# Projecting 10,000 graph nodes from raw rows, with the edge targets' second projection computed at the edges

**Profile.** How to read it: one execution, slowest core, us unless ns; L and a number is a source line. 1 busy time by engine, 2 the same in 40 slices (tenths; PEclk the granted TensorE clock), 3 DMA queues, 4 the chain that set the end, 5 groups by cost and what they waited for, 6 DMA issues and landing times.

```text
span 1843.7 us, 27480 instructions
## 1 busy us (share of the span) xinstructions
PE 1641.3 (89%) x8361; PEld 1266.5 (69%) x8361; DVE 1209.4 (66%) x2315; ACT 729.4 (40%) x1263; POOL 715.3 (39%) x741
## 2 busy tenths in 40 slices
PE   4899999999958667299999999399999999999997
PEld 3788888888844224188887777277777777777775
DVE  4655555555515566568787777567777777777775
ACT  3344445544413228000000000066666666566663
POOL 2211122222228850146555554534444444444432
PEclk9899999999979888788888888699999999999999
DMA  9344444444154442279989889576767667676420
GB/s 236 88 134 134 133 124 119 117 115 125 46 161 121 110 136 65 104 175 231 254 236 248 250 226 247 169 222 207 223 210 219 213 203 211 214 214 191 129 63 14
DMA packets 136558, 305.93 MB, mean 166 GB/s; under 512 B 78543, under 2 KB 80845, under 8 KB 129067
## 3 DMA queue, kind: packets, MB, share of 16 engines
q1 hardware_dynamic: 67001, 175.73, 36.1%
q0 software_dynamic: 66208, 108.34, 19.2%
q10 hardware_dynamic: 3234, 20.48, 3.6%
HBM read 219.78 MB, written 138.85 MB: 195 GB/s over the span
## 4 chain that ended last, share of the span: by engine, by line
PE 66%; DMA 18%; POOL 5%; DVE 4%; issue 3%; SPq 3%; ACT 1%; DVEq 0%; POOLq 0%; ACTq 0%
DMA rows_x<-cx 14%; PE psum L1845 12%; PE psum L1532 12%; PE psum L1534 11%; PE psum L1533 11%; PE psum L1813 6%; PE psum L1557 4%; PE psum L1550 3%; PE psum L1843 3%; POOL xls L620 2%; POOL td L624 2%; PE psum L1699 1%; SPq L424 1%; DMA node_table<-xld 1%; PE psum L1568 1%
## 5 line engine op out<-in xcount | busy, mean ns | idle before, releaser
L1845 PE MATMUL psum<-w_raw,gl 128*128 128x512 f32 x528 | 269.4, 592 | 0.0
L869 ACT ACTIVATE xt_hi<-psum 128x512 fp32r<-128x512 f32 x264 | 150.8, 597 | 239.8 <-PE psum L1813 239.8
L1459 DVE TENSOR_TENSOR xt_lo<-psum,xt_hi 128x512 fp32r<-128x512 f32 x264 | 176.3, 688 | 79.7 <-ACT xt_hi L869 79.6
L1472 DVE SCALAR_TENSOR_TENSOR xb<-psum,xb 128x512 f32<-128x512 f32 x264 | 176.1, 687 | 28.5 <-PE psum L1845 28.4
L1813 PEld LDWEIGHTS psum<-ident,xn 128*128 128x128 f32 x1056 | 126.5, 142 | 94.0 <-issue 68.5
L971 DVE TENSOR_TENSOR axt_lo<-psum,axt_hi 128x500 fp32r<-128x500 f32 x160 | 108.5, 678 | 108.3 <-ACT axt_hi L748 108.3
L863 ACT ACTIVATE xn<-xb 128x1024 f32<-128x1024 f32 x132 | 156.1, 1232 | 55.7 <-DMA xb<-rows_x,idx_in 55.7
L712 POOL DMA_INDIRECT out<-xb,idx_in x132 | 134.4, 1018 | 106.5 <-issue 60.0
L847 ACT ACTIVATE aggt_hi<-psum 128x500 fp32r<-128x500 f32 x40 | 21.6, 586 | 381.7 <-PE psum L1729 381.7
L1813 PE MATMUL psum<-ident,xn 128*128 128x128 f32 x1056 | 150.1, 275 | 25.1 <-ACT xn L863 24.5
L700 POOL DMA_INDIRECT xb<-rows_x,idx_in x132 | 146.1, 1107 | 57.6 <-issue 52.9
(11 more groups left out here) (274 smaller groups left out, 3958.5 us busy)
## 6 DMA issues: line engine op xcount, KB each, us to landing
rows_x<-cx SPq DMA_DIRECT2D x20, 1806.0 KB
w_raw<-in_L_ffn_W SPq DMA_DIRECT2D x140, 256.0 KB, 6.4
cx<-in_x SPq DMA_DIRECT2D x20, 1792.0 KB
ax<-in_x SPq DMA_DIRECT2D x19, 1792.0 KB
node_table<-trow ACTq DMA_DIRECT2D x19, 896.0 KB
node_table<-xld SPq DMA_DIRECT2D x10, 500.0 KB
rows_x<-cx SPq DMA_DIRECT2D x20, 209.6 KB
cx<-in_x SPq DMA_DIRECT2D x20, 208.0 KB
```

Source lines behind the costliest of these rows:

```text
L869: act.activation(xt_hi[:, 2 * q:2 * q + 2, :].rearrange("p k n -> p (k n)"), T_R[q % 2], ACT.Copy).then_inc(r_hi, 1)
L1459: dve.tensor_tensor(xt_lo[:, 2 * q:2 * q + 2, :].rearrange("p k n -> p (k n)"), T_R[q % 2], xt_hi[:, 2 * q:2 * q + 2, :].rearrange("p k n ...
L1472: dve.scalar_tensor_tensor(piece, Y[u], 0.5, piece, ALU.mult, ALU.add).then_inc(r_res, 1)
L1845: pe.matmul(Y[u], gl2[:, t % 2, rows], w3_raw[:, t % N3, HALF * n:HALF * (n + 1)], start=False, stop=True, skip_group_check=True).then_inc ...
```

**Timings so far.**

| | us |
|---|---|
| three runs | 1845.0, 1842.78, 1845.75 |
| their median | 1845.0 |
| span of the profiled execution | 1843.7 |
| PE busy, share of the span | 1641.3 (89%) |
| DVE busy | 1209.4 (66%) |
| ACT busy | 729.4 (40%) |
| node stage, to ScalarE's last copy into `trow` | 533.4 |
| edge stage, first gather to last gathered rows landed | 541.4 to 677.5 |

**Computes.**

```python
def _L0_gnn_ref(x, edge_index, rms_w, W_down, Wl, Wr, att, W_up):   # called with _layernorm(x)
    ms = jnp.mean(jnp.square(x), axis=-1, keepdims=True)
    x = x * jax.lax.rsqrt(ms + EPS) * rms_w
    x = x @ W_down                          # h: 10000 x 1024 -> 10000 x 256
    xl = (x @ Wl).reshape(n, H, D)          # left projection,  256 -> 256
    xr = (x @ Wr).reshape(n, H, D)          # right projection, 256 -> 256
    msg = xl[src] + xr[dst]                 # 5000 edges and one loop for each node
    act = jnp.where(msg > 0, msg, NEG_SLOPE * msg)
    e = jnp.einsum('ehd,hd->eh', act, att)
    ...                                     # softmax over each target's edges
    out = jax.ops.segment_sum(alpha[..., None] * xl[src], dst, num_segments=n)
    return out.reshape(n, HID) @ W_up
# x = x + gnn; then top 2 of 8 experts by scores = layernorm(x) @ expert_tokens.T, and the experts' MLPs
```

**Change tried.** The names in short: `wdx` holds, for each block `k`, the 256 columns of rms_w x W_down and the 8 columns of the expert tokens, less the mean of each column over all 1024 inputs (so that a row's own mean drops out of the product); `wdx_hi` is its high part, with 8 more columns for the low part of the tokens (`WX` = 272); `wd_lo` is the low part of the 256.

- The raw rows `ax` are turned, with no normalisation ahead (`norm`, `nbias` and `sig` are gone). One bank holds four blocks `k` of one row tile, so a row tile takes two turns. The turned rows are the stationary operand and the weights the moving one: for each `k` three products of 272, 256 and 272 columns. h and the scores come out with rows on partitions.
- ACT scales h by 1/rms (the power -0.5 of the variance) while it copies it into the second half of the table's row (`scale_rows`); the scores are summed unscaled by DVE (`score_part`). The table now holds the left projection and h itself.
- PE turns h (two transposes), ACT and DVE split it, and `left` makes the left projection: six products of 256 columns.
- The right projection is made in the edge stage for the 125 targets of a chunk: `td`'s second half (h) is turned and split, and 12 products for a chunk add it to both kinds of message in PSUM; the identity matmuls of the second summand are gone. The slope and the sums by head of a batch follow one batch later than before.
- Three buffers for `ax` where there were two; the loads wait for turns and moments. SP issues the stores of the table, in place of ACT. The weights' transfer and their centring come ahead of the first rows' moments; the group loop is written out (80 row tiles) in place of hardware loops.
- The splitting of later weights moves from batches 4 to 15 to batches 8 to 19, and the routing weights are made in four pieces.

```diff
-            def score_products(g, k):
-                for n, right in enumerate((axt_hi, axt_lo)):
-                    last = pe.matmul(S_A[:, 0:G], tok_st[:, k, :], right[:, k % 4, :], start=k == 0 and n == 0,
...
-            def left_right(g, par, j):
...
-            def body(g, par):
-                for k in range(KD):
-                    if k + 2 < KD:
-                        turn(g, par, k + 2)
...
+            def turn(n):
+                i, half = n // 2, n % 2
+                g, j = i // J, i % J
+                wait(pe, a_lo, n - 2)
...
+                for k in range(4):
+                    at = D * j + 128 * (4 * half + k)
+                    last = pe.transpose(T_A[n % 3][:, P * k:P * (k + 1)], ax[:, g % NAX, at:at + 128], ident[0:P, 0:P])
+            def down(i, half):
+                n = 2 * i + half
+                pe.wait_ge(a_lo, n + 1)
...
+                into = H_A[i % 2][0:P, 0:WX]
+                for k in range(4 * half, 4 * half + 4):
+                    at = slice(P * (k % 4), P * (k % 4 + 1))
+                    high, low = axt_hi[:, n % 4, at], axt_lo[:, n % 4, at]
+                    pe.matmul(into, high, wdx_hi[:, k, :], start=k == 0, stop=False, skip_group_check=True)
+                    pe.matmul(into[:, 0:HID], high, wd_lo[:, k, :], start=False, stop=False, skip_group_check=True)
+                    last = pe.matmul(into, low, wdx_hi[:, k, :], start=False, stop=k == KD - 1, skip_group_check=True)
+            def turn_h(i):
+                pe.wait_ge(a_hev, i + 1)
+                wait(pe, a_hlo, i)
...
+            def left(i):
+                pe.wait_ge(a_hlo, i + 1)
+                wait(pe, a_xev, i - 1)
...
+            for i in range(NROW):
+                down(i, 0)
...
+                if i + 1 < NROW:
+                    turn(2 * i + 2)
+                if i >= 1:
+                    turn_h(i - 1)
+                down(i, 1)
+                if i + 1 < NROW:
+                    turn(2 * i + 3)
+                if i >= 1:
+                    left(i - 1)
```

In `add_rows` of the edge stage:

```diff
                 for kind in range(2):
-                    for n, rows in enumerate((ahead[kind], td[:, t, :, HID:2 * HID])):
-                        last = pe.matmul(bank[2 * (t % 2) + kind][0:P, :], ident[0:P, 0:P], rows,
-                                         start=n == 0, stop=n == 1, skip_group_check=True)
-                last.then_inc(b_sum, 1)
+                    pe.matmul(bank[2 * (t % 2) + kind][0:P, :], ident[0:P, 0:P], ahead[kind], start=True, stop=False,
+                              skip_group_check=True)
+                for q in range(CG):
+                    c = CG * b + q
+                    pe.wait_ge(b_hlo, c + 1)
...
+                    for kind in range(2):
+                        for m in range(KH):
+                            rows = slice(P * m, P * (m + 1))
+                            last = product(bank[2 * (t % 2) + kind][0:P, HID * q:HID * (q + 1)],
+                                           (hd_hi[:, c % 2, rows], hd_lo[:, c % 2, rows]),
+                                           (wr_hi[:, m, :], wr_lo[:, m, :]), False, m == KH - 1)
+                    last.then_inc(b_xr, 1)
```

ScalarE and VectorE, the loop over row tiles and the loop over batches:

```diff
+            for i in range(NROW):                       # ScalarE
+                if i + 1 < NROW:
+                    high(2 * i + 2)
+                if i >= 1:
+                    high_h(i - 1)
+                scale_rows(i)
+                if i + 1 < NROW:
+                    high(2 * i + 3)
+                if i >= 1:
+                    empty_left(i - 1)
...
+            for i in range(NROW):                       # VectorE
+                g, j = i // J, i % J
+                if i + 1 < NROW:
+                    low(2 * i + 2)
+                if i >= 1:
+                    low_h(i - 1)
+                if g + 1 < NG:
+                    bn_a(g + 1, 2 * j)
+                if i + 1 < NROW:
+                    low(2 * i + 3)
+                score_part(i)
...
+            def body_b(b, t):                           # VectorE, edge stage
...
+                for q in range(CG):
+                    low_d(CG * b + q)
...
+                if b >= 1:
+                    sum_scores(b - 1)
```

623 lines of the change are left out of this document (289 added, 334 removed).

**Effect.** Faster: a run takes 6.4% less time than it did.

| | before | changed |
|---|---|---|
| median of the runs, us | 1843.89 (4 runs, 1841.89 to 1845.75) | 1727.35 (4 runs, 1720.88 to 1731.52) |
| ratio, 95% interval | | 0.936 (0.934 to 0.938) |
| span of the profiled execution | 1843.7 | 1719.2 |

The forecast was 1724, range 1706 to 1760; the time is 3 us above it. That says little of the steps, because two errors of some 5 and 8 us point in opposite directions. The same kernel, run five times more on another chip, had a median of 1717.53 us and a ratio of 0.933 (0.931 to 0.936). So the changed kernel's own ratio is known to about 0.003, or 5 us.

A forecast was written before the change was run, and what follows sets the result against it. The prediction took PE's instruction stream to bound the node stage and POOL's gathers the edge stage; 1843.7 - 124.6 (node stage) + 4 (edge stage) = 1723.1 us span, median 1.3 above: 1724, range 1706 to 1760.

The forecast's parts named there:

- Bound of the node stage: Node stage: PE's stream of instructions sets the stage, PE being busy 238.78 of 240 us at clock 0.99.
- Row tile 4.71 + 0.06: Node stage: PE's work takes 4.71 us a row tile, plus 0.06 allowed for `left` waiting for h's low part: 4.77.
- Third rival: Products' stationary loads are not hidden: 240 us more in the node stage, 18 in the edge stage, 1982 in all; chance 0.03.
- First rival: Node stage: row tiles wait for ACT and DVE; at 0.5 us a row tile the time is 1759; chance 0.12.
- Start at 30, bounds 26 and 36: Node stage start: row tile 1 begins at 30 us, after W_down's landing, sums, centring, group 0's moments and `low(2)`.
- End of the node stage 408.8, then 8.0 us: Last copy ends at 408.8, 124.6 us earlier than before; the first gather comes 8.0 us later, as before.
- The later weights' transfer, behind the stores on SP, has until batch 4: Edge stage start: the later weights' transfer on SP has time until batch 4; no cost was put on it.
- Stores moved to SP at nothing: Node stage: moving the table's stores to SP, behind the loads, costs nothing.
- Edge stage +4: Edge stage: the middle costs 0 under POOL's 6.5 us a batch; tail 1.5 us more, 4 in all with cold first batches.
- Second rival: Edge stage becomes PE's at the lower clock, 10.0 us a batch: up to 1794, likelier 1759; chance 0.07.
- From the maximum on as before: After the edge stage: from the maximum, at 686.14 before, to the end nothing changes.
- The sum: Whole kernel: 1843.7 - 124.6 + 4 = 1723.1 us for the span; the median of the runs 1.3 above: 1724.

The follow-up runs named there:

- all pairs: Against the changed kernel, POOL issues the edge map's scatters two groups at a time until they are done; ratio 0.943 (0.941 to 0.946).
- the fourth pair: Against the changed kernel, map scatters two groups at a time in the first four groups only, later weights first turned in batch 5; ratio 0.933 (0.931 to 0.935).

**Why the prediction came out, point by point.**

- **Bound of the node stage: right.** Leaving out products shortened the row tile, and DVE work that ate the room lengthened it at once.
- **Row tile 4.71 + 0.06: right in the 4.71.** 4.72 us, with its parts: pitch 0.12, turns 0.35 and 0.43 up to what stands behind them, transposes of h 0.13 and the longer product behind them. The allowance of 0.06, put down to `left` waiting, was spent otherwise: 0.05 us a row tile less makes 4.0 us over 79, and three slow row tiles near the start took 3.0 us back.
- **Third rival, loads not hidden: false.** 0.12 us between products of which each has a new stationary. The rule of the Trainium skill, "TensorE: Matmul & The Clock Gate", "The mechanism", that a load overlaps only where its row group differs, would by the rival's price have made this row tile some 3 us longer; the measured 4.72 decides against it for these full-height operands. The prediction read only this half of the section. The other half of the same section of the Trainium skill says that a load is also pulled ahead of running products when it goes to the background weight buffer; no run here shows where a load goes.
- **First rival, waits for ACT and DVE: false as a forecast, right on how near it was.** The slack reckoned as nothing is 0.2 us; with 0.6 us more on DVE it comes true, at 0.43 us a row tile.
- **Start at 30, bounds 26 and 36: right,** 29.3, and by the chain named: what delays the weights by 6.9 us delays everything by 7.6.
- **End of the node stage 408.8, then 8.0 us: right in numbers (408.3, 7.6), the second by luck.** The 8.0 was taken from before as a whole, where POOL's last scatter was issued at 500.06 and had no part in it. Now the map's scatters do: with them out of the way the gap is 4.4 us in five profiles, so 3.2 us of the 7.6 are theirs and not the stores' landing.
- **"The later weights' transfer, behind the stores on SP, has until batch 4": the step that failed.** I had looked at what stands ahead of the transfer on SP among the stores and not at the wait for the map that stands there too. Before, the same wait did no harm because the map's last scatters were over long before the stage ended, and the transfer went out 17.6 us ahead of the first gather. Now it was issued 2 us behind it and landed at 465.85, in the midst of the gathers (without the wait for the map it went out at 410.57, 10 us ahead); its price is 11.3 us of waiting and some 8 to 13 us of the edge stage.
- **Stores moved to SP at nothing: right for this direction;** the way back costs 4 us or more.
- **Edge stage +4: wrong by 5, +9.0.** Two of its terms hold: the middle costs nothing (POOL's pace) and the tail from landing to the maximum is 569.71 - 559.60 = 10.1, as reckoned. The other 2.5 us, for cold first batches, show nowhere: without the wait the stage takes 141 to 146 us where before took 144.8, so its real price lies between -3.6 and +0.8, and the excess is the wait. Why it can be shorter than before is open. (The eight rows given for "one batch before" on PE are two batches of four identity matmuls each; the sum reckoned with four.)
- **Second rival, TensorE the bound at the low clock: false.** POOL keeps its pace, and in both profiles of the changed kernel the clock was 0.91 to 1.00 from 480 to 560, where the rival wanted the lower level.
- **From the maximum on as before: 8.1 us shorter in the profile.** Thirteen profiles of kernels with the same code there spread from 1149.5 to 1157.1, mean 1153.6, so 4 us of these 8 are this one execution. Whether the other 4 belong to the change can't be told from the single profile of before.
- **The sum.** Predicted span 1723.1, measured 1719.2: -0.5 (node stage) - 0.4 (to the gather) + 5.0 (edge stage, 153.8 against 148.8) - 8.1 (rest) = -4.0. The hit is partly luck: the missed wait was hidden by a short rest, and inside the first term a start 0.7 us early and row tiles 4.0 us cheaper in sum were made up by three slow row tiles (+3.0) and an end 1 us longer. The median of the runs, 1727.35, has less of that luck.

**What to carry to other kernels.**

When a stage is shortened, list for every transfer issued behind it not only the queue's entries but each wait that stands ahead on the same queue, and ask whose end it waits for: a chain that used to be over early (here the map's scatters) may now end last. The first user of such data stands in an in-order stream, so one late transfer holds all that is queued behind its first use, and through the buffers even the engine that sets the pace. And where two chains are within 0.2 us of each other, price both before a product is removed or work is moved: here 0.94 us less work gave 0.59, and 0.6 us of reordering cost 0.43.

**What the runs showed of the hardware that was not expected.**

- The last map scatter stood 3.5 to 11.0 us on POOL with no releaser named in twelve of fourteen profiles, and 8.31 and 5.34 us with one named in the other two, at whatever time it was issued: at 273.84 with all pairs, at 414.42 in the changed kernel, at 500.06 in the kernel before, 33 us ahead of the end of its node stage. What it waits for was not found.
- In the 76 places of the fourteen profiles where POOL waited for a group's two scatters, it was released 2.2 to 10.0 us behind the second issue's end in 72 and 10.9 to 12.7 us behind it in four; no cause was found. Where an engine waits for such small transfers, its schedule needs room for the worst of them: the fourth pair cost the node stage 11 us.
- A stall of TensorE costs more than its length: in the window where it lost 7.8 us of 20 the granted clock was 0.78. In the kernel with all pairs, from 30 us to the last copy, TensorE stood 15.0 us against 2.5, and was busy 381.7 us against 375.8 for the same number of instructions (some 3,160), at a mean clock of 0.97 against 1.00; the last copy came 18.5 us later.
- The issue of two stores of the node table took 0.8 us in most groups and up to 2.83 us in some, on ACT's queue and on SP's alike (2.72). It costs time only where an engine, here TensorE, needs the issuing one next.
